# Linear attention: keys times rows first, then times the value weight, with the second product at the end of a turn in front of the last gate

### What is the reference?

```python
def _L1_attn_ref(x, Wq, Wk, Wv, Wg, bg, Wo):      # x is layer-normalised here
    q, k, v, g = split_heads(x @ Wq), split_heads(x @ Wk), split_heads(x @ Wv), split_heads(x @ Wg + bg)
    q = jax.nn.elu(q) + 1.0
    k = jax.nn.elu(k) + 1.0
    g = jax.nn.sigmoid(g)
    kv = jnp.einsum('bhnd,bhne->bhde', k, v)
    k_sum = k.sum(axis=-2)
    z = 1.0 / jnp.clip(jnp.einsum('bhnd,bhd->bhn', q, k_sum), 1e-06)
    out = jnp.einsum('bhnd,bhde->bhne', q * SCALE, kv)
    out = out * z[..., None] * g
    return merge_heads(out) @ Wo
```

### What does the change do?

The product of keys and values is regrouped: instead of v = x Wv and then kv = k^T v, the kernel forms x^T k (XK, two halves of two 512-column products) and then (x^T k)^T Wv. The second product contracts over the 128 columns of x at once, so `keys_values` has 16 small products where it had 32. The last column of the normalised rows, minus the sum of the others, is replaced by ones (GpSimd copies the other 127 columns each turn), and Wv has its last row subtracted once, so the sum of keys comes with it. V and its four copies on ACT go; two copies of XK come. Q and G move to banks (j+2)%4, Q(0) to an earlier place; `keys_values` and its copies now handle the next batch at the end of the turn, in front of the last G and its tanh.

```diff
...
         neg = k.sb("neg", [P, UNITS, HU])
         k_feat = k.sb("k_feat", [P, TILES, INNER])
         qT = k.sb("qT", [P, PAIRS, SEQ])
-        v1 = k.sb("v1", [P, TILES, HEADS, DH1])
+        xn1 = k.sb("xn_ones", [P, TILES, DIM])
+        pick = k.sb("pick_last_row", [P, P])
+        wv1 = k.sb("wv_less_last_row", [P, HEADS, DH1])
+        xk = k.sb("rows_keys", [P, HALVES, HU])
         kv = k.sb("kv", [P, PAIRS, 2 * DH1])
...
         xn_ready = Signal(k, "xn_ready")
         xT_ps = Signal(k, "xT_in_psum", credit=1)
         xT_sb = Signal(k, "xT_ready", credit=1)
-        k_ps, v_ps, q_ps, g_ps = (Signal(k, f"{n}_in_psum", per=UNITS) for n in "kvqg")
+        xn1_ready = Signal(k, "xn_ones_ready")
+        k_ps, q_ps, g_ps = (Signal(k, f"{n}_in_psum", per=UNITS) for n in "kqg")
+        xk_ps = Signal(k, "rows_keys_in_psum", per=HALVES, credit=1)
+        xk_sb = Signal(k, "rows_keys_ready", per=HALVES)
         k_neg, q_neg = (Signal(k, f"{n}_negative_part", per=UNITS) for n in "kq")
         k_exp, q_exp = (Signal(k, f"{n}_exp", per=UNITS) for n in "kq")
         k_sb, q_sb = (Signal(k, f"{n}_ready", per=UNITS) for n in "kq")
-        v_sb = Signal(k, "v_ready", per=UNITS)
...
-                def project_rows(b, lag, j, w, was_read, done, bank_lag):
-
-                    t, h = j // 2, j % 2
+                def K(b, lag, j):
                     if j == 0:
                         pe.wait_ge(xT_sb.sem, xT_sb.at(b, lag))
-                    pe.wait_ge(was_read.sem, was_read.at(b, bank_lag, j))
-                    nc.tensor.matmul(bank[j][:, :], xT[:, t * P:(t + 1) * P], w[:, h * HU:(h + 1) * HU],
-                                     start=True, stop=True).then_inc(done.sem, 1)
-
-                def project_columns(b, lag, j, w, was_read, done):
-
-                    pe.wait_ge(was_read.sem, was_read.at(b, lag, j))
+                    pe.wait_ge(g_sb.sem, g_sb.at(b, lag - 1, (j + 2) % UNITS))
+                    nc.tensor.matmul(bank[j][:, :], xT[:, j // 2 * P:(j // 2 + 1) * P], k.wk[:, j % 2 * HU:(j % 2 + 1) * HU],
+                                     start=True, stop=True).then_inc(k_ps.sem, 1)
+
+                def XK(b, lag, h):
+                    if h == 0:
+                        pe.wait_ge(xn1_ready.sem, xn1_ready.at(b, lag))
+                    pe.wait_ge(k_sb.sem, k_sb.at(b, lag, 2 + h))
+                    for t in range(TILES):
+                        last = nc.tensor.matmul(bank[h][:, :], xn1[:, t, :], k_feat[:, t, h * HU:(h + 1) * HU],
+                                                start=(t == 0), stop=(t == TILES - 1))
+                    last.then_inc(xk_ps.sem, 1)
+
+                def Q(b, lag, j):
+                    if j < 2:
+                        pe.wait_ge(k_sb.sem, k_sb.at(b, lag, j + 2))
+                    else:
+                        pe.wait_ge(xk_sb.sem, xk_sb.at(b, lag, j - 2))
                     for i in range(2):
                         c = 2 * j + i
-                        last = nc.tensor.matmul(bank[j][:, i * SEQ:(i + 1) * SEQ], w[:, c * P:(c + 1) * P], xT[:, :],
+                        last = nc.tensor.matmul(bank[(j + 2) % UNITS][:, i * SEQ:(i + 1) * SEQ], k.wq[:, c * P:(c + 1) * P], xT[:, :],
                                                 start=True, stop=True)
-                    last.then_inc(done.sem, 1)
-
-                def K(b, lag, j):
-                    project_rows(b, lag, j, k.wk, g_sb, k_ps, lag - 1)
-
-                def V(b, lag, j):
-                    project_rows(b, lag, j, k.wv, k_sb, v_ps, lag)
-
-                def Q(b, lag, j):
-                    project_columns(b, lag, j, k.wq, v_sb, q_ps)
+                    last.then_inc(q_ps.sem, 1)
 
                 def G(b, lag, j):
-                    project_columns(b, lag, j, k.wg, q_sb, g_ps)
-
-                def keys_values(b, g):
-                    if g == 0:
-                        pe.wait_ge(k_sb.sem, k_sb.at(b))
-                        pe.wait_ge(v_sb.sem, v_sb.at(b))
-                    pe.wait_ge(o_sb.sem, o_sb.at(b, -1, OUTS - 2 + g))
+                    pe.wait_ge(q_sb.sem, q_sb.at(b, lag, j))
+                    for i in range(2):
+                        c = 2 * j + i
+                        last = nc.tensor.matmul(bank[(j + 2) % UNITS][:, i * SEQ:(i + 1) * SEQ], k.wg[:, c * P:(c + 1) * P], xT[:, :],
+                                                start=True, stop=True)
+                    last.then_inc(g_ps.sem, 1)
+
+                def last_row():
+                    pe.wait_ge(ready, 3)
+                    for h in range(HALVES):
+                        last = nc.tensor.matmul(bank[4 + h][:, :], pick[:, :], k.wv[:, h * HU:(h + 1) * HU], start=True, stop=True)
+                    last.then_inc(row_ps, 1)
+
+                def keys_values(b, lag, g):
+                    pe.wait_ge(xk_sb.sem, xk_sb.at(b, lag, g))
+                    pe.wait_ge(o_sb.sem, o_sb.at(b, lag - 1, OUTS - 2 + g))
                     for i in range(PAIRS // HALVES):
-                        for t in range(TILES):
-                            for r in range(2):
-                                h = 2 * (g * (PAIRS // HALVES) + i) + r
-                                last = nc.tensor.matmul(bank[4 + g][r * 64:(r + 1) * 64, i * DH1:(i + 1) * DH1],
-                                                        k_feat[:, t, h * DIM_HEAD:(h + 1) * DIM_HEAD], v1[:, t, h, :],
-                                                        start=(t == 0), stop=(t == TILES - 1))
+                        for r in range(2):
+                            h = 2 * (g * (PAIRS // HALVES) + i) + r
+                            last = nc.tensor.matmul(bank[4 + g][r * 64:(r + 1) * 64, i * DH1:(i + 1) * DH1],
+                                                    xk[:, g, (h % 8) * DIM_HEAD:(h % 8 + 1) * DIM_HEAD], wv1[:, h, :],
+                                                    start=True, stop=True)
                     last.then_inc(kv_ps.sem, 1)
...
+                for part, n in ((K, UNITS), (XK, HALVES), (Q, UNITS), (G, UNITS)):
+                    for j in range(n):
                         part(0, 0, j)
+                pe.wait_ge(wv1_sb, 3)
+                for g in range(HALVES):
+                    keys_values(0, 0, g)
                 transpose_x(0, 1)
                 with pe.Fori(0, BATCHES - 1) as b:
-                    for g in range(HALVES):
-                        keys_values(b, g)
...
                     apply_heads(b, 2)
-                    V(b, 1, 0)
                     transpose_heads(b, 0)
                     apply_heads(b, 3)
-                    V(b, 1, 1)
+                    Q(b, 1, 0)
                     apply_heads(b, 4)
-                    V(b, 1, 2)
+                    XK(b, 1, 0)
                     transpose_heads(b, 1)
                     apply_heads(b, 5)
-                    V(b, 1, 3)
-                    Q(b, 1, 0)
+                    XK(b, 1, 1)
+                    Q(b, 1, 1)
                     apply_heads(b, 6)
                     transpose_heads(b, 2)
-                    Q(b, 1, 1)
+                    Q(b, 1, 2)
                     apply_heads(b, 7)
-                    Q(b, 1, 2)
+                    Q(b, 1, 3)
                     transpose_heads(b, 3)
-                    Q(b, 1, 3)
                     G(b, 1, 0)
+                    G(b, 1, 1)
                     project_out(b, 0)
-                    G(b, 1, 1)
+                    G(b, 1, 2)
                     project_out(b, 1)
-                    G(b, 1, 2)
+                    keys_values(b, 1, 0)
+                    keys_values(b, 1, 1)
                     G(b, 1, 3)
                     transpose_x(b, 2)
                 b = BATCHES - 1
-                for g in range(HALVES):
-                    keys_values(b, g)
                 for n in range(OUTS):
                     apply_heads(b, n)
...
-                def copy_v(b, lag, j):
-                    if j == 0:
+                def copy_xk(b, lag, h):
+                    if h == 0:
                         act.wait_ge(kv_ps.sem, kv_ps.at(b, lag - 1))
-                    t, h = j // 2, j % 2
-                    act.wait_ge(v_ps.sem, v_ps.at(b, lag, j))
-                    nc.scalar.copy(v1[:, t, h * HEADS // 2:(h + 1) * HEADS // 2, 0:DIM_HEAD],
-                                   bank[j][:, :].rearrange("p (h d) -> p h d", d=DIM_HEAD)).then_inc(v_sb.sem, 1)
-
-                def copy_kv(b, g):
+                    act.wait_ge(xk_ps.sem, xk_ps.at(b, lag, h))
+                    nc.scalar.copy(xk[:, h, :], bank[h][:, :]).then_inc(xk_sb.sem, 1)
...
+                def copy_kv(b, lag, g):
                     if g == 0:
-                        act.wait_ge(o_ps.sem, o_ps.at(b, -1))
-                    act.wait_ge(kv_ps.sem, kv_ps.at(b, 0, g))
...
-                for j in range(UNITS):
-                    copy_v(0, 0, j)
+                for h in range(HALVES):
+                    copy_xk(0, 0, h)
```

(111 more changed lines are left out.)

### Where does the old version spend its time?

How to read it: one execution, slowest core, us unless ns; L and a number is a source line. 1 busy time by engine, 2 the same in 40 slices (tenths; PEclk the granted TensorE clock), 3 DMA queues, 4 the chain that set the end, 5 groups by cost and what they waited for, 6 DMA issues and landing times.

```text
span 2781.9 us, 46330 instructions
## 1 busy us (share of the span) xinstructions
PE 2280.2 (82%) x14898; PEld 1765.6 (63%) x14898; DVE 1359.5 (49%) x4148; ACT 1312.6 (47%) x2615; POOL 580.7 (21%) x655
## 2 busy tenths in 40 slices
PE   4979989656687788849999999999967659678974
PEld 3979979545354455637787777777756536345654
DVE  5867767533243333435556555555544314243443
ACT  4755557423233333436666666666633324233432
POOL 2112210153333243220000000000013361432234
PEclk9999999778798999969999999999987779799986
DMA  6070000011112122210000000000001111212222
GB/s 218 0 284 3 0 0 0 11 41 50 44 46 55 53 64 56 52 26 1 0 0 0 0 0 0 0 0 0 0 8 32 39 50 51 57 50 68 72 53 71
DMA packets 123489, 108.02 MB, mean 39 GB/s; under 512 B 14524, under 2 KB 103092, under 8 KB 123008
## 3 DMA queue, kind: packets, MB, share of 16 engines
q1 hardware_dynamic: 105952, 77.05, 8.8%
q0 software_dynamic: 16384, 27.68, 4.0%
q10 hardware_dynamic: 1056, 2.10, 0.3%
HBM read 51.86 MB, written 60.82 MB: 41 GB/s over the span
## 4 chain that ended last, share of the span: by engine, by line
PE 42%; another core or an unknown queue 6%; DVE 3%; issue 3%; ACT 1%; POOL 0%; DMA 0%; POOLq 0%; DVEq 0%; ACTq 0%; SPq 0%
PE lin_bank L897 8%; PE lin_bank L905 7%; PE moe_bank L1479 4%; PE lin_bank L967 4%; PE moe_bank L1493 4%; PE lin_bank L943 4%; PE moe_bank L1483 4%; PE lin_bank L930 2%; PE lin_bank L959 2%; DVE lin_heads L1158 1%; DVE moe_act L1645 1%; PE moe_bank L1469 1%; PE moe_bank L1437 0%; PE moe_bank L1444 0%
## 5 line engine op out<-in xcount | busy, mean ns | idle before, releaser
L1549 ACT ACTIVATE moe_fc<-moe_bank,all_b_fc 128x512 f32<-128x512 f32 (+3 forms) x448 | 244.2, 549 | 708.8 <-PE moe_bank L1479 351.9
L1397 POOL DMA_INDIRECT rows_in<-moe_xn,moe_put_at x256 | 250.1, 977 | 1363.2 <-DVE moe_put_at L1633 1229.5
L1479 PE MATMUL moe_bank<-moe_rowsT,all_w_fc 128*128 128x512 f32 (+3 forms) x896 | 385.4, 515 | 162.4 <-issue 69.8
L1645 DVE SCALAR_TENSOR_TENSOR moe_act<-moe_bank,all_b_moe_gate,moe_fc 128x512 f32<-128x512 f32 (+3 forms) x448 | 256.0, 576 | 429.2 <-PE moe_bank L1483 201.7
L1483 PE MATMUL moe_bank<-moe_rowsT,all_w_gate 128*128 128x512 f32 (+3 forms) x896 | 374.2, 501 | 29.8 <-DVE moe_act L1645 15.6
L1407 POOL DMA_INDIRECT moe_landed<-rows_out,moe_take_at x256 | 255.8, 999 | 506.5 <-issue 271.3
L1479 PEld LDWEIGHTS moe_bank<-moe_rowsT,all_w_fc 128*128 128x128 f32 x896 | 165.9, 214 | 247.9 <-issue 123.2
L1493 PE MATMUL moe_bank<-all_w_proj,moe_act 128*128 128x128 f32 x2432 | 303.0, 281 | 19.3 <-issue 18.2
L1493 PEld LDWEIGHTS moe_bank<-all_w_proj,moe_act 128*128 128x128 f32 x2432 | 292.4, 198 | 19.9 <-issue 18.6
L1483 PEld LDWEIGHTS moe_bank<-moe_rowsT,all_w_gate 128*128 128x128 f32 x896 | 176.2, 212 | 172.2 <-issue 119.9
L1654 DVE TENSOR_TENSOR moe_expert_out<-moe_bank,all_b_proj 128x512 f32<-128x512 f32 (+3 forms) x112 | 58.1, 519 | 420.3 <-remote 242.8
(11 more groups left out here) (208 smaller groups left out, 3712.5 us busy)
## 6 DMA issues: line engine op xcount, KB each, us to landing
moe_rows<-rows_in SPq DMA_DIRECT2D x48, 256.0 KB
rows_out<-moe_expert_out SPq DMA_DIRECT2D x48, 256.0 KB
rows_in<-all_zeros SPq DMA_DIRECT2D x1, 9728.0 KB, 28.0
rows_out<-all_zeros SPq DMA_DIRECT2D x1, 9728.0 KB, 53.1
rows_in<-moe_xn,moe_put_at POOLq DMA_INDIRECT x256
moe_landed<-rows_out,moe_take_at POOLq DMA_INDIRECT x256
moe_rows<-rows_in SPq DMA_DIRECT2D x16, 192.0 KB
rows_out<-moe_expert_out SPq DMA_DIRECT2D x16, 192.0 KB
```

Source lines behind the costliest of these rows:

```text
L1397: nc.gpsimd.indirect_dma_start(k.rows_in, bass.IndirectOffsetOnAxis(put_at[:, i, h:h + 1], 0), xn[:, b % XN, t, :], None, bounds_check=ROW ...
L1479: nc.tensor.matmul(bank[FC + j % 2][:, 0:c.width], k.w_fc[:, e, j * P:(j + 1) * P], rowsT[:, i % 2, 0:c.width], start=True, stop=True).the ...
L1549: nc.scalar.activation(fc[:, j, 0:c.width], bank[FC + j % 2][:, 0:c.width], ACT.Identity, bias=k.b_fc[:, e * MC + j:e * MC + j + 1]).then_ ...
L1645: nc.vector.scalar_tensor_tensor(act_in[:, i % 2, j, 0:c.width], bank[GATE + j % 2][:, 0:c.width], k.b_moe_gate[:, e * MC + j:e * MC + j + ...
```

### How long did it take before?

| | |
|---|---|
| time, median of 3 | 2779.41 us |
| the profiled execution | 2783.69 us, span 2781.9 us |
| PE busy over the span | 2280.2 us (82%) |
| ACT, DVE busy over the span | 1312.6 us (47%), 1359.5 us (49%) |
| linear stage: PE in the 250 us from 1500 to 1750 us | 249.36 us busy, clock 1.00 |
| `keys_values` (L930) | 2048 records, first at 1255.1 us, last at 2044.3 us |

### What happened to the run time?

The edit cost 2.4% of the run time.

The changed kernel takes 2848.01 us (median of 8 runs, 2841.8 to 2849.2), the kernel before 2781.52 us in the same comparison: a ratio of 1.0239, 95% interval 1.0222 to 1.0255, 66 us slower. The profiled execution of the changed kernel took 2850.76 us, its span is 2849.0 us.

What follows compares the result with a forecast made beforehand. The prediction took the linear stage as bound by TensorE work laid end to end (busy 249.36 of 250 us). +1.5 us a turn, 46 us over 31 turns, less about 3 us in the tail, gave 2822 us, range 2796 to 2846.

Steps and rivals of the forecast that it cites:

- Keys times values falls from 2.02 us to about 1.0: At the end of each turn, 32 records instead of 64 were to save TensorE 1.0 us per turn.
- The first key projection waits about 1.2 us: At the end of a turn, TensorE was to idle 1.2 us behind kv copies, last tanh and xT copy on ScalarE.
- The first query projection waits 1.0 us: Early in the turn, TensorE was to idle 1.0 us until key feature 2 frees the bank Q(0) takes.
- The last transpose of heads is 0.3 us later: Query feature 1, now ahead of the last divide on DVE, was to delay this transpose by an estimated 0.3 us.
- The sum is +1.5 us a turn: In the linear stage's loop, -1.0 + 1.2 + 1.0 + 0.3 = +1.5 us a turn, 46 us over 31 turns.
- The tail is 3 us shorter: After the loop, the tail no longer opens with `keys_values` and its copies, which was to save about 3 us.

### Why was the prediction wrong?

The change made the kernel 66 us slower (2848.0 against 2781.5 us) because its new order leaves TensorE without work at two places of each turn of the loop. At the end of a turn, keys times values had covered the last tanh and the copy of the transposed rows; moved in front of the last gate projection it covers neither, and the first key projection waits for 1.15 us. Early in the turn, the first query projection had been given a PSUM bank that is freed only by the third key feature, and it waits for 0.85 us there. (A value projection of 0.86 us used to stand ahead of that place; no run put a product back, so its share is read from the order alone.) With keys times values put at the very end of the turn the kernel took 1.0076 times the time before, with the projections put back on their old banks alone 1.0096, with both 0.9949, where the change has 1.0239. The two edits together took 2.46 us off a turn to which the change had added 1.87. So the two waits, with some 0.2 us lost around each, are more than the whole loss, and the regrouped products without them are a gain of 0.5%.

The direction and both waits were forecast; the time was not. The prediction said 2822 us, with 2796 to 2846 as its range, and the kernel took 2848.0. Point by point:

- *Keys times values falls from 2.02 us to about 1.0, from its start to the next start.* It takes 1.08 us: 0.94 saved.
- *The first key projection waits about 1.2 us at the end of the turn.* It waits 1.15 us (from the transposes of the rows to its start 1.53 us, where the next start had come after 0.32: 1.21 more), so the size held, but not the whole reason. The prediction put the two copies of its result (kv) on ScalarE in front of the last tanh. With the product and these copies moved ahead of the output projections the tanh started 1.07 us after its projection instead of 1.27, and the key projection still waited 1.05 us. The copies are 0.1 us of it; the rest is that only the transposes stand behind the last gate projection.
- *The first query projection waits 1.0 us for key feature 2 (the third).* From the product in front of it to its start it is 1.46 us, where the same kind of product takes 0.45 to the next start: 1.01 us more, of which the profile calls 0.85 a wait. With the old bank it starts with no wait.
- *The last transpose of heads is 0.3 us later.* From the start of the query projection in front of it to its own start it is 1.36 us after and 1.09 before: 0.27 us.
- *The sum is +1.5 us a turn.* It is +1.87, 58.1 us over 31 turns. This step failed: the sum had no term for the restarts. A projection behind a wait, or behind the small products of keys times values, takes 0.97 us to the next start instead of 0.87, and the new order has one at the first query projection and one at the last gate projection; the first of the small products starts 1.88 us after the output projection, where another projection started after 1.78 us. With 0.03 us at the first transpose of heads that is 0.33 us a turn, and with 0.06 us less saved it closes the gap to 0.01: -0.94 + 1.21 + 1.01 + 0.27 + 0.33 = 1.88. (The 789.2 us from which the prediction took its turn run to the last record of the last group; from first start to first start it is 787.38 us, which leaves the turn at 25.4 us.)
- *The tail is 3 us shorter.* This term failed too. From the last keys times values to the end of the stage it is 16.70 us before and 16.66 after: nothing was won. The heads that follow start 2.07 us behind its start before and 2.27 after, as the last gate projection and the transposes now stand between.
- *The first batch was put at nothing, without a reason.* It takes 25.32 us instead of 20.12: 2.5 us for two more products of the value weight in front of the key projections, and 2.9 us because the products of rows and keys run at about half clock.

So the loop cost 12 us more than forecast, the first batch 5, the tail 3: 20 of the 26 us between 2822 and 2848. Of the rest, 2 us are the kernel before itself, whose median was 2779.4 us when the prediction was made and 2781.5 in the comparison, and 4 us lie in the unchanged stages; no run looks into those.

One wait holds back all later products of TensorE. This shows at the first query projection, which started at 1604.97 us. The divide that frees the bank of the next product, one for the heads, had ended at 1604.32, so that product could have gone ahead; it started at 1605.94. The Trainium skill, "PSUM — Partial Sum Buffer", section "Engine vs sequencer instructions", says that matmuls start and complete in program order; this trace agrees. The restart shows in the weight load: the query projection's load and its product both start at 1604.97, while in an unbroken run of projections the load starts 0.1 us or more ahead of the product (at 1622.27 for the value projection of 1622.38 in the kernel before). The Trainium skill, "TensorE: Matmul & The Clock Gate", section "Step-by-step: what each phase is for", says that weight loads are pulled ahead of matmuls in flight; here they are in the unbroken run, and not past the wait.

### What carries over to other kernels?

Work that is moved or removed on an engine that is always busy may have been the cover of someone else's chain: before moving it, count what the engines behind it still have to do at that moment, and what that engine, here TensorE, has left to do meanwhile. When a product is put at a new place in the order, check which bank it writes and who reads that bank last; here only the number of the bank cost 1.1 us a turn. In a sum of waits, add the restart behind each, and price the first batch and the end of the loop by their own rows.

### What did the runs show of the hardware?

In the first batch of the changed kernel TensorE (PE) waits for 3.74 us in front of the products of rows and keys, and then runs them at about half clock. The timeline, and the windows view of four stretches, of the changed kernel:

```profile
1253.30 6.69 PE L910 MATMUL lin_bank<-lin_k_feat,lin_xn_ones 128*128 128x512 f32 x8 [3.74 <-DVE lin_k_feat L1175]
```

```profile
1246.00:1253.30 7.30, 3.56 (x9) 1.33 (x8) 2.22 (x4) 5.63 (x9) 0.00 (x0) 0.95 0.00 0
1253.30:1257.00 3.70, 3.70 (x5) 1.63 (x6) 1.73 (x4) 0.00 (x0) 0.00 (x0) 0.50 0.00 0
1257.00:1259.80 2.80, 2.80 (x5) 1.05 (x4) 0.00 (x0) 0.58 (x1) 0.00 (x0) 0.58 0.00 0
1259.80:1263.70 3.90, 3.64 (x17) 2.85 (x15) 0.69 (x1) 3.13 (x6) 0.40 (x1) 1.00 0.00 0
```

And of the kernel before, the wait in front of the value projections, which stand at that place there, and the stretches of its key and value projections:

```profile
1243.47 3.82 PE L897 MATMUL lin_bank<-all_wv,lin_xT 128*128 128x512 f32 x8 [0.97 <-DVE lin_k_feat L1138]
```

```profile
1234.90:1242.50 7.60, 7.00 (x10) 2.70 (x10) 0.60 (x2) 3.46 (x6) 0.00 (x0) 0.57 0.00 0
1243.40:1247.10 3.70, 3.63 (x8) 1.46 (x9) 1.98 (x3) 3.23 (x7) 0.00 (x0) 1.00 0.00 0
```

The granted clock of the changed kernel is 0.95 of full speed while the key projections run and the wait passes, 0.50 (the 1.2 GHz level) for the first part of the products of rows and keys, 0.58 on average for the rest, and 1.00 (2.4 GHz) for the query projections that follow. The four products took 6.52 us to the next start. The value projections of the kernel before, four products of the same columns, came after a wait of 0.97 us, ran at clock 1.00 and took 3.66 us; so the products behind the long wait took 2.9 us more. All four experiments have the same wait of 3.74 us with a low clock behind it (0.54 to 0.67 on average), and these products then take 5.2 to 6.4 us.

The wait was long because the key projections were quick. In the kernel before, they came, behind two transposes, after 25.70 us without a product and ran at the low clock (0.57, 6.33 us busy). In the changed kernel the two extra products of the value weight took the low stretch (0.54 from 1242.3 to 1246.0 us), and the key projections were busy for 3.60 us. The key features, made by other engines, came no sooner: the next product starts 7.33 us after the first key projection, where it was 7.31.

In the loop PE waits up to 1.4 us at a time, three times a turn, and the granted clock stays at 1.00. There taking a wait away gave back 1.08 us for the 0.85 us that the profile names at the query projection, and 1.35 for the 1.15 at the end of a turn: the waits cost their length and some 0.2 us each, and nothing by the clock.
